# A four-layer network on eight cores: the adapter's residual made from the turned input in the up product's bank, and down products of the last tile put off

**Profile.** One profiled execution on the slowest core, in us unless ns is written; L12 is line 12 of the kernel. 1 busy time (PEld: TensorE's weight loads), 2 busy tenths in 40 slices (PEclk: granted clock), 3 DMA queues, 4 the chain that ended last, 5 costly groups with the idle time before them and its releaser, 6 DMA issues.

```text
span 140.7 us, 2983 instructions; the slowest of 8 cores (139.1 to 140.7 us)
## 1 busy us (share of the span) xinstructions
PE 128.2 (91%) x1130; PEld 92.9 (66%) x1130; DVE 88.3 (63%) x190; ACT 78.2 (56%) x158; POOL 56.1 (40%) x83
## 2 busy tenths in 40 slices
PE   6989999999989899999996988999999999997590
PEld 2438677677556766577565556779798999986250
DVE  0068777699793157654385478651647169996793
ACT  4179665993479969975986268541443344131120
POOL 4024983000200008696369020332325668992500
PEclk9999999999999999999999999999999999999965
DMA  4999999998999999999999999997034970000013
GB/s 103 322 275 268 216 387 412 321 320 267 408 312 332 367 289 348 374 272 345 314 315 354 309 310 282 299 210 177 6 62 85 270 249 15 0 0 0 0 46 110
DMA packets 9405, 32.89 MB, mean 234 GB/s; under 512 B 1365, under 2 KB 4334, under 8 KB 6574
## 3 DMA queue, kind: packets, MB, share of 16 engines
q1 hardware_dynamic: 9072, 32.15, 73.8%
q10 hardware_dynamic: 318, 0.55, 1.0%
HBM read 30.04 MB, written 2.65 MB: 232 GB/s over the span
## 4 chain that ended last, share of the span: by engine, by line
PE 55%; DVE 21%; POOL 8%; ACT 8%; issue 6%; POOLq 0%; DVEq 0%
PE bank_h L1176 7%; PE bank_pair L76 4%; PE bank_h L1103 4%; PE bank_pair L1243 3%; PE bank_pair L78 3%; PE bank_pair L77 3%; PE bank_g L1291 3%; PE bank_p L1253 2%; POOL act_lo L499 2%; DVE wu L1007 2%; POOL wa_lo L443 2%; DVE prod L791 2%; PE bank_p L78 2%; PE bank_p L76 2%; PE bank_p L77 2%
## 5 line engine op out<-in xcount | busy, mean ns | idle before, releaser
L499 POOL TENSOR_TENSOR act_lo<-act_f,act_hi 128x256 fp32r<-128x256 f32 x15 | 11.9, 795 | 22.1 <-ACT act_hi L733 22.1
L1176 PE MATMUL bank_h<-ring,small 128*32 128x512 f32 x128 | 16.9, 601 | 0.0
L491 POOL TENSOR_TENSOR wc_lo<-wc_raw,wc_hi 128x1024 fp32r<-128x1024 f32 x6 | 14.1, 2363 | 5.8 <-ACT wc_hi L586 4.6
L409 POOL TENSOR_SCALAR mean_sq<-sumsq 128x2 f32<-128x2 f32 x6 | 1.2, 196 | 33.9 <-ACT xn L535 33.4
L733 ACT ACTIVATE act_hi<-act_f 128x256 fp32r<-128x256 f32 x16 | 6.7, 419 | 13.0 <-DVE act_f L989 13.0
L921 DVE TENSOR_REDUCE s_max<-bank_pair 128x8 f32<-128x512 f32 x8 | 5.5, 690 | 9.3 <-PE bank_pair L1243 9.3
L76 PE MATMUL bank_pair<-h_hi,wc_hi 128*128 128x256 f32 x32 | 9.4, 292 | 0.8 <-issue 0.8
L76 PE MATMUL bank_p<-h_hi,wc_hi 128*128 128x256 f32 x32 | 9.1, 283 | 0.0
L77 PE MATMUL bank_pair<-h_lo,wc_hi 128*128 128x256 f32 x32 | 8.9, 279 | 0.0
L78 PE MATMUL bank_pair<-h_hi,wc_lo 128*128 128x256 f32 x32 | 8.9, 278 | 0.0
L77 PE MATMUL bank_p<-h_lo,wc_hi 128*128 128x256 f32 x32 | 8.9, 278 | 0.0
(11 more groups left out here) (228 smaller groups left out, 392.8 us busy)
## 6 DMA issues: line engine op xcount, KB each, us to landing
ring<-w_hyper SPq DMA_DIRECT2D x16, 1024.0 KB, 11.7
wc_raw<-w_ffn SPq DMA_DIRECT2D x3, 1024.0 KB, 10.3
ring<-w_up SPq DMA_DIRECT2D x3, 512.0 KB, 8.4
nat<-natural_rows SPq DMA_DIRECT2D x2, 768.0 KB, 10.6
ring<-w_down SPq DMA_DIRECT2D x1, 1024.0 KB, 15.1
wb<-w_attn SPq DMA_DIRECT2D x1, 1024.0 KB, 17.9
adapter_weights<-hy_out SPq DMA_DIRECT2D x16, 64.0 KB, 7.3
adapter_weights<-hy_more SPq DMA_DIRECT2D x16, 64.0 KB, 6.3
```

The lines of the kernel that those rows point to most:

```text
L491: pool.tensor_tensor(wc_lo[:, i, cols], wc_raw[:, i, cols], wc_hi[:, i, cols].bitcast(F32), ALU.subtract).then_inc(ffn_lo_made, 1)
L499: pool.tensor_tensor(act_lo[:, m], act_f[:, m % 2], act_hi[:, m].bitcast(F32), ALU.subtract).then_inc(act_lo_made, 1)
L1176: ins = pe.matmul(bank_h[32 * j:32 * (j + 1), :], cond2[:, :], slot_of(HYPER_PIECE[k])[:, j * 512:(j + 1) * 512], start=True, stop=True)
```

**Old kernel.**

- median of 3 runs: 142.54 us (141.74 to 143.14)
- profiled execution's own time: 142.51 us
- its span, slowest core (0): 140.7 us (all cores: 139.1 to 140.7)
- busy share of the span: PE 91%, DVE 63%, ACT 56%, POOL 40%
- granted TensorE clock, core 0, 111 to 135 us: 1.00
- the same, 135 to 137 us / 137 to 140 us: 0.52 / 0.50
- last up product of the adapter (four records): from 136.07 us, for 1.06 us
- chain that ended last: PE 55%, DVE 21%, POOL 8%, ACT 8%, issue 6%
- four output stores, median from issue to landing: 1.9 us

**Computes.**

```python
# end of layer 1: x + f_alpha * (silu(h @ gate_w.T) * (h @ hidden_w.T) @ out_w.T + out_b)
# layer 2
out = (input - mean) * rsqrt(var + EPS) * weight + bias
tar_bias = tanh(convInfo @ lin_w.T + lin_b)[:, None, :]
x = (out + tar_bias) * weight + bias
# layer 3, an adapter with weights of its own for each sequence
Wd_b = Wd + ((h_lang @ Wdd.T + bdd) * 0.1).reshape(B, BN, D)
Wu_b = Wu + ((h_lang @ Wdu.T + bdu) * 0.1).reshape(B, D, BN)
down = relu(einsum("bld,bnd->bln", x, Wd_b) + bd)
return x + einsum("bln,bdn->bld", down, Wu_b) + bu
```

**Patch.**

- The residual of the adapter is no longer made in the natural layout. ScalarE adds the up bias to the turned input, `x_b = x_t + b_up`, and TensorE multiplies it with the identity into the bank of the up product (`d_straight`), which turns it back; the up product is then accumulated on top. The result is copied out of the bank by ScalarE instead of added by VectorE.
- With that go the two kinds of natural rows (and their broadcast loads), GpSimd's two operations on each of tiles 0 and 1, and VectorE's two on each of tiles 2 and 3.
- Two of VectorE's sums of adapter weights (`wu` of block 1) move: the first from ahead of `act_f` 15 to behind the last low half, the second from the end to between the normalisations of tiles 2 and 3.
- In the last four steps only tile 2's down products follow the up products. Those of tile 3 for M = 9, 10 and 11 come just ahead of tile 2's last one, and those for M = 12 to 15 behind it.

```diff
@@ -466,10 +464,6 @@
                     for c in range(DC):
                         pool.tensor_copy(columns(N_FA, c), by_tile(C_FA, c)).then_inc(cols_made, 1)
                         pool.tensor_scalar(columns(N_BIAS, c), by_tile(C_FA, c), out_b[:, c:c + 1], None, ALU.mult).then_inc(cols_made, 1)
-                    pool.wait_ge(lin_made, 2 * DC + 1)
-                    for c in range(DC):
-                        pool.tensor_scalar(columns(N_LIN, c), by_tile(C_LIN, c), b_up[:, c:c + 1], None, ALU.add).then_inc(cols_made, 1)
-                        pool.tensor_copy(nat_cols[:, c, 3 * NB:NAT], l2_w2[:, c:c + 1]).then_inc(cols_made, 1)
 
                 split_a(1)
                 rsqrt_a(0)
@@ -497,12 +491,6 @@
                     m = M % FC
                     pool.wait_ge(act_hi_made, M + 1)
                     pool.tensor_tensor(act_lo[:, m], act_f[:, m % 2], act_hi[:, m].bitcast(F32), ALU.subtract).then_inc(act_lo_made, 1)
-
-                def d_natural(T):
-                    pool.wait_ge(d_xn_made, T + 1)
-                    pool.tensor_tensor(result[:, T], xn[:, T], w2_nat[:, :], ALU.mult).then_inc(d_xo_pool, 1)
-                    pool.wait_ge(d_xo_pool, 2 * T + 1)
-                    pool.tensor_tensor(result[:, T], result[:, T], nat[:, T, N_LIN], ALU.add).then_inc(d_xo_pool, 1)
 
                 for m in range(FC):
                     act_low(m)
@@ -518,8 +506,6 @@
                     if m == 2:
                         rsqrt_d(0)
                         rsqrt_d(1)
-                    if m in (4, 5):
-                        d_natural(m - 4)
                 rsqrt_d(2)
                 rsqrt_d(3)
 
...
@@ -748,8 +734,30 @@
                             squares_b(1)
                         if g == 0 and m == 6:
                             norm_high(1)
-                for T in range(TILES):
-                    relu(T)
+                def bias_up(T):
+                    g, i = divmod(T, 2)
+                    tok = slice(i * P, (i + 1) * P)
+                    for c in range(DC):
+                        act.wait_ge(d_xt_made, DC * T + c + 1)
+                        act.activation(x_b[:, g, c, tok], x_t[:, g, c, tok], ACT.Identity, bias=b_up[:, c:c + 1]).then_inc(d_xb_made, 1)
+
+                def results_out(T):
+                    g, i = divmod(T, 2)
+                    act.wait_ge(d_out_done, T + 1)
+                    act.activation(result[:, T], d_out[g][i][:, 0:D], ACT.Copy).then_inc(d_res_made, 1)
+
+                bias_up(0)
+                bias_up(1)
+                relu(0)
+                relu(1)
+                results_out(0)
+                results_out(1)
+                bias_up(2)
+                relu(2)
+                bias_up(3)
+                relu(3)
+                results_out(2)
+                results_out(3)
 
             @block.vector
             def _(dve):
...
@@ -1023,25 +1031,14 @@
                 def d_condition(T):
                     g, i = divmod(T, 2)
                     dve.wait_ge(d_turned, max(T + 1, 2))
+                    if T == 0:
+                        dve.wait_ge(lin_made, 2 * DC + 1)
                     for c in range(DC):
                         dve.scalar_tensor_tensor(
                             out=x_t[:, g, c, i * P:(i + 1) * P].rearrange("p (b l) -> p b l", l=L),
                             in0=d_turn_bank[T][:, c * BT + i * P:c * BT + (i + 1) * P].rearrange("p (b l) -> p b l", l=L), scalar=l2_w2[:, c:c + 1],
                             in1=CT[:, C_LIN, c, 2 * T:2 * T + 2].unsqueeze(2).to_broadcast([P, 2, L]),
                             op0=ALU.mult, op1=ALU.add).then_inc(d_xt_made, 1)
-
-                def d_natural(T):
-
-                    dve.wait_ge(d_xn_made, T + 1)
-                    dve.tensor_tensor(result[:, T], xn[:, T], w2_nat[:, :], ALU.mult).then_inc(d_xo_dve, 1)
-                    dve.wait_ge(d_xo_dve, 2 * (T - 2) + 1)
-                    dve.tensor_tensor(result[:, T], result[:, T], nat[:, T, N_LIN], ALU.add).then_inc(d_xo_dve, 1)
-
-                def results_out(T):
-                    g, i = divmod(T, 2)
-                    dve.wait_ge(d_out_done, T + 1)
-                    dve.wait_ge((d_xo_pool, d_xo_dve)[g], 2 * i + 2)
-                    dve.tensor_tensor(result[:, T], d_out[g][i][:, 0:D], result[:, T], ALU.add).then_inc(d_res_made, 1)
 
                 for m in range(FC):
                     activate(0, m)
@@ -1076,25 +1073,19 @@
                     if m == 6:
                         d_condition(0)
                         d_condition(1)
-                        whole_weights(1, 1, 0)
                 last = BLOCKS * FC - 1
                 dve.wait_ge(act_hi_made, last + 1)
                 dve.tensor_tensor(act_lo[:, last % FC], act_f[:, last % 2], act_hi[:, last % FC].bitcast(F32), ALU.subtract).then_inc(act_lo_last, 1)
+                whole_weights(1, 1, 0)
                 c_residual(2)
                 layer_stats(2)
                 c_residual(3)
                 layer_stats(3)
                 layer_norm(2)
+                whole_weights(1, 1, 1)
                 layer_norm(3)
                 d_condition(2)
                 d_condition(3)
-                whole_weights(1, 1, 1)
-                results_out(0)
-                results_out(1)
-                d_natural(2)
-                results_out(2)
-                d_natural(3)
-                results_out(3)
 
             @block.tensor
             def _(pe):
...
@@ -1385,19 +1376,26 @@
                                                 start=(c == 0), stop=(c == DC - 1))
                     ins.then_inc(d_down_done, 1)
 
-                def d_up(T):
+                def d_straight(T):
 
                     g, i = divmod(T, 2)
-                    pe.wait_ge(d_relu_done, T + 1)
-                    pe.wait_ge(wu_made, T + 1)
+                    pe.wait_ge(d_xb_made, DC * (T + 1))
                     if T == 0:
                         pe.wait_ge(on_made, PAIRS)
                         pe.wait_ge(c_prod_done, BLOCKS * FC)
                     if T == 3:
                         pe.wait_ge(c_scaled, T)
+                    for c in range(DC):
+                        pe.matmul(d_out[g][i][:, c * P:(c + 1) * P], x_b[:, g, c, i * P:(i + 1) * P], ident[:, :], start=(c == 0), stop=False)
+
+                def d_up(T):
+
+                    g, i = divmod(T, 2)
+                    pe.wait_ge(d_relu_done, T + 1)
+                    pe.wait_ge(wu_made, T + 1)
                     for s in range(2):
                         rows, tok = slice(s * L, (s + 1) * L), slice((2 * i + s) * L, (2 * i + s + 1) * L)
-                        ins = pe.matmul(d_out[g][i][rows, 0:D], down[:, g, tok], wu[:, 2 * T + s], start=True, stop=True)
+                        ins = pe.matmul(d_out[g][i][rows, 0:D], down[:, g, tok], wu[:, 2 * T + s], start=False, stop=True)
                     ins.then_inc(d_out_done, 1)
 
 
@@ -1480,8 +1478,10 @@
                         b_turn_back(1)
                     if M in HYPER_AT_C:
                         hyper(HYPER_AT_C[M])
-                    if 3 <= M < FC or M >= FC + 3:
+                    if 3 <= M < FC or FC + 3 <= M < FC + 4:
                         c_out(M - 3)
+                    if M >= FC + 4:
+                        c_down(M - 3, 0)
                     if M == 3:
                         b_out(1)
                     if M == 6:
@@ -1494,18 +1494,27 @@
                     if M == FC + 6:
                         d_turn(0)
                         d_turn(1)
-                for M in range(BLOCKS * FC - 3, BLOCKS * FC):
-                    for i in range(2):
-                        c_down(M, i)
+                last = BLOCKS * FC - 1
+                for M in (last - 2, last - 1):
+                    c_down(M, 0)
+                for M in (last - 6, last - 5, last - 4):
+                    c_down(M, 1)
+                c_down(last, 0)
+                for M in range(last - 3, last + 1):
+                    c_down(M, 1)
                 d_down(0)
                 d_down(1)
+                d_straight(0)
                 d_up(0)
+                d_straight(1)
                 d_up(1)
                 d_turn(2)
                 d_turn(3)
                 d_down(2)
                 d_down(3)
+                d_straight(2)
                 d_up(2)
+                d_straight(3)
                 d_up(3)
```

More of the change, by code:

```diff
@@ L50 @@
 SCORE_SCALE = (HEAD / D) ** 0.5
-N_FA, N_BIAS, N_LIN = range(3)
-NAT = 3 * NB + 1
+N_FA, N_BIAS = range(2)
+NAT = 2 * NB
 C_NORM, C_AG, C_AB, C_AA, C_FG, C_FB, C_FA, C_LIN = range(8)
@@ L127, in build @@
         nat_rows = sbuf("nat_rows", [P, D])
-        w2_nat = sbuf("w2_nat", [P, D])
         sumsq = sbuf("sumsq", [P, TILES])
@@ L153, in build @@
             [("km1", [P, 2, DC * BS, L], F32), ("q1", [P, DC * BS, 2, L], F32)]
-            + [(n, [P, DC, BT], F32) for n in ("o0", "o1")] + [("hy_more", [P, 2, 2, 512], F32), ("nat", [P, TILES, 3, D], F32)])
```

(22 more changed lines are left out.)

**Predicted.** A chain of waits between the engines was taken to set the end. Gains and losses of 1.6 - 0.3 + 0.9 - 0.3 = 1.9 us took 142.54 to 140.6 us, range 139.6 to 141.9.

**Effect.** The kernel now needs 0.73% less time.

The kernel after takes 141.31 us (median of 20 runs, 140.69 to 145.13) against 142.17 us for the kernel before in the same series: a ratio of 0.9927, with a 95% interval of 0.9905 to 0.9948, or 0.7% less. The medians are of all runs; the ratio leaves out three slow ones of the kernel after, over 1.5% above its fastest, and the profiled one (143.15 us) is among them.

A forecast was written before the change was run, and what follows sets the result against it.

The forecast's parts named there:

- First step: In the tail, without GpSimd's natural rows: VectorE reaches activation 15 about 1.5 us earlier, tile 2's residual starts 1.6 us earlier.
- Second step: TensorE before tile 2's turning: straight products (0.43 us each) and put-off half-downs use up 0.85 us slack, losing 0.3 us.
- Third step: At the very end: ScalarE's copy follows the last up product, 0.9 us gained; bias additions and straight products cost 0.3 us.
- the likeliest case: Whole kernel: faster than the kernel before by over 1%, chance 0.70.
- "within 1%": Whole kernel: time within 1% of the kernel before, chance 0.25.
- the two 0.3 us: Losses allowed: 0.3 us on TensorE before tile 2's turning, 0.3 us at the end for bias additions and straight products.
- The rival: Tail: granted clock falls earlier, roughly 5 us of TensorE work at half speed, end at 143.1 us; no chance of its own.

**Why the time came out at 141.31 us.**

**The main cause.** The change gains by what it takes off GpSimd, and TensorE gives part of that back. Times of stages count here from the start of the first stage-D normalisation, on core 1; the cores that kept the full clock agree within 0.05 us. With only GpSimd's operations on the natural rows left out of the kernel before, the last result came 1.15 us earlier (a ratio of 0.988, 0.982 to 0.994); the whole change brought it 0.89 us earlier (a ratio of 0.9927, 0.9905 to 0.9948). In between lie two additions to TensorE's queue: the straight products (the multiplications with the identity that turn the residual back) and the down products of tile 3 put off behind tile 2's last one. With the old order of down products put back into the changed kernel, the last result came another 0.49 us earlier. So the three parts are: GpSimd freed, 1.15 us gained; the rest of the adapter's residual moved to ScalarE and TensorE, with VectorE's weight sums shifted, 0.23 us gained (18.19 to 17.96 us behind the first stage-D normalisation); the down products put off, 0.49 us lost. 1.15 + 0.23 - 0.49 = 0.89. The middle part is small because two large ones nearly cancel: VectorE's queue at the end gave 1.60 us, and with the straight products left out of the changed kernel the last result came 1.50 us earlier.

**First step, tile 2's feed-forward residual about 1.6 us earlier: right in size, wrong in part of its reason.** It started 1.51 us earlier. TensorE's wait for activation 14 (the low half of `act_f` 14) fell from 1.24 us (core 0; 1.19 on core 1) to 0.38 us. Most of it came by way of VectorE: once GpSimd's natural rows were no longer beside them, its two sums of `wu` ahead of activation 13 took 1.82 us instead of 2.37, and its two of `wd` ahead of activation 14 took 1.28 us instead of 2.03. Together that is 1.30 us, and activation 14 started 1.30 us earlier (4.53 us instead of 5.83). Timeline of core 1, two rows of the kernel before, then one of the kernel after:

```profile
120.21 2.37 DVE L1007 TENSOR_TENSOR wu<-wu,base 128x512 f32<-128x512 f32 x2
...
122.83 2.03 DVE L1007 TENSOR_TENSOR wd<-wd,base 128x512 f32<-128x512 f32 x2
```

```profile
122.02 1.28 DVE L1015 TENSOR_TENSOR wd<-wd,base 128x512 f32<-128x512 f32 x2
```

With GpSimd's operations alone left out of the kernel before, the sums took 1.82 and 1.28 us too, so it is these operations that had slowed them. The Trainium skill, page "SBUF — State Buffer", section "SBUF: two separate sides", has VectorE's operations with two SBUF inputs and GpSimd's exclude one another on a shared port pair, each for a whole instruction. The longer rows on both engines agree with that in direction; how long either was held, no row shows. But the prediction had the three down products of tile 3 fill a wait for activation 15 and so take part in this gain: with the old order the residual started at 8.43 us instead of 8.36, so they brought 0.07 us. GpSimd's operations account for 1.15 us of the 1.51 (8.72 us with them alone left out, against 9.87), which leaves 0.29 us (8.72 to 8.43) for the sum of `wu` that VectorE puts off behind activation 15. That last share is argued; it has no run of its own.

**Second step, "about 0.3 us of the gain is lost" on TensorE between that residual and the turning of tile 2: this is the step that failed.** When tile 3's adapter input was made, 0.62 of the 1.51 us were left: 0.89 lost. At the turning of tile 2 nothing was left at all, and the sum closes on rows: 1.51 us earlier, plus the 0.85 us that TensorE had waited there before, less 1.28 us for two pairs of straight products (0.64 each), less 1.08 us for three more down products standing behind tile 2's last one (12 passes at 0.12 us follow it instead of 3), makes 0.00; measured 0.01. The prediction named both items. It priced a pair at 0.43 us from the up products' columns, where it took 0.64, and it never added the put-off products' time to the sum against the 0.85 us of slack. With its own price of a pair and the measured 1.08 us (1.6 + 0.85 - 0.86 - 1.08 = 0.5) the turning of tile 2 would have come out 0.5 us earlier, 1.1 us lost and not 0.3. The normalisation of tile 3 still came 1.18 us earlier, and then waited for TensorE to turn the tile; with the products back in the old order it was TensorE that waited (0.60 us ahead of tile 3's turning).

Why a pair of straight products takes 0.64 us shows in the start times of its records in the trace of the changed kernel (core 1). Each straight product has two records, and the four of tile 1 start at 130.69, 130.90, 131.01 and 131.12 us, the up product behind them at 131.33. Between records of this kind lie 0.11 us, so four of them make about the 0.43 us of the estimate. What it lacked is 0.10 us more behind the first record and again behind the last; why it is lost there, no row shows. A turning has one record, and four in a row start 0.11 us apart (121.47 to 121.80). A tile's two turnings take 0.28 us in the tail (from 131.91 to 132.19), so a pair of straight products takes 2.3 times as long, with twice as many records. The Trainium skill, page "TensorE: Matmul & The Clock Gate", section "Terms", gives the transpose mode as 4 times faster for FP32. Here it is 2 times by records and 2.3 by the pair, and that measurement decides.

**Third step, 0.9 us back at the end because VectorE's queue no longer holds the last result, less 0.3 us for ScalarE's additions of bias and the straight products there: both terms too small, the net too large.** That queue is gone: from the end of the last up product to the last result it was 2.04 us before and is 0.44 after, 1.60 gained. The prediction read 0.9 from a core whose clock had fallen to 0.52 there, which made the up products late but not the result: that core's last result came 19.39 us behind the first normalisation, against 19.34 to 19.39 on the cores at full clock. The other term, the way from tile 3's adapter input to the end of the last up product, grew from 1.86 to 3.19 us, by 1.33 and not 0.3: two more pairs of straight products stand in it, 1.28 us. Net, the end brought 0.27 us where 0.6 was forecast.

**The range and the chances.** 141.31 us lies within 139.6 to 141.9, above the 140.6 forecast. The forecast gain of 1.9 us was 0.9 to 1.0 too large, so the likeliest case (0.70, faster by over 1%) did not come; it fell in "within 1%" (0.25). That it lies in the range is in part luck. TensorE took back 0.59 and 1.03 us more than the two 0.3 us allowed for, and VectorE's queue at the end, read 0.70 us too small, made up for part of it; with 0.9 us there and all else as measured, the time would have been 142.0 us, outside the range. The rival, a granted clock that falls earlier in the tail, did not show: in the profiled execution of the changed kernel all eight cores held 1.00 from 120 us to their last up product.

**What to carry to other kernels.**

When a change moves work from an engine with a queue in the way to the engine that does the most, add up that engine's whole queue from the gain to the end, item by item, against its waits: here 0.85 us of slack had to take 2.36 us, 1.28 of new products and 1.08 of products moved there. Products put off must go where the engine would wait. Put behind the last product that another engine is waiting for, they let that engine start in time but delay everything that follows in their own queue. Price a short group of products by the time to the next group, and not by its columns alone. Take the length of a tail from a core at full clock.

**What the runs showed of the hardware.**

- GpSimd's operations on the natural rows slowed VectorE's sums beside them: two sums of 128x512 fp32 took 2.37 us beside them and 1.82 us with them left out, two others 2.03 and 1.28 us.
- A plain fp32 product with the identity (128x128) leaves two records in the trace and a turning leaves one; in a row, the records of both start 0.11 us apart. A pair of such products took 0.64 us to the next group, a pair of turnings 0.28.
- With the new order of down products alone, a wait of 2.14 us on TensorE was followed, on one core, by 0.50 of the clock from 127 to 130 us, though the engine was busy again; the passes then started 0.21 us apart instead of 0.12. The same kernel's other cores held 1.00 from 120 to 131 us, core 1 after a wait of 2.11 us, so such a wait does not bring it on every core. The kernel took 143.97 us, 1.4% over the kernel before, while on its cores at full clock the last result was only 0.75 us later.
- A half clock at the very end cost nothing as long as another engine held the result: in the kernel before, 0.52 from 135 to 137 us moved the last up product by 0.74 us (18.04 against 17.30 us behind the first normalisation), while the last result came at 19.39 us, as on core 6, whose clock stayed at 1.00.
